# The shared expert of the last feed-forward moved from the gather phase to the sort phase

**Profile.** One profiled execution on the slowest core, in us unless ns is written; L12 is line 12 of the kernel. 1 busy time (PEld: TensorE's weight loads), 2 busy tenths in 40 slices (PEclk: granted clock), 3 DMA queues, 4 the chain that ended last, 5 costly groups with the idle time before them and its releaser, 6 DMA issues. The chain is left out here.

```text
span 2181.5 us, 32140 instructions
## 1 busy us (share of the span) xinstructions
PE 1846.0 (85%) x11320; PEld 1243.4 (57%) x11341; DVE 1269.7 (58%) x2611; ACT 765.0 (35%) x2820; POOL 866.6 (40%) x856
## 2 busy tenths in 40 slices
PE   5998989895899995556999999997899979995695
PEld 4663323333777772225888888885555546664472
DVE  5776999995166647991545554443563235555434
ACT  4772221220256643332333333332111125661240
POOL 4663445542064434550555555553000013331345
PEclk8999999996699996556999999997799969996797
DMA  5000000003110000003000000001000000004253
GB/s 223 2 1 1 0 0 0 0 0 95 54 30 2 1 1 1 0 1 135 2 1 2 2 1 2 1 1 60 0 1 0 1 23 2 1 1 169 87 134 123
DMA packets 20743, 63.27 MB, mean 29 GB/s; under 512 B 4701, under 2 KB 13085, under 8 KB 18261
## 3 DMA queue, kind: packets, MB, share of 16 engines
q1 hardware_dynamic: 16228, 49.41, 6.3%
q0 software_dynamic: 4368, 11.93, 2.1%
HBM read 50.95 MB, written 10.35 MB: 28 GB/s over the span
## 5 line engine op out<-in xcount | busy, mean ns | idle before, releaser
L559 ACT ACTIVATE prb<-ps,nmx 128x128 f32<-128x128 f32 x1024 | 361.6, 376 | 97.9 <-DVE nmx L518 97.6
L553 POOL TENSOR_TENSOR prb<-prb,rden 128x512 f32<-128x512 f32 x256 | 265.9, 1039 | 318.3 <-DVE rden L523 318.2
L1346 POOL TENSOR_TENSOR arena<-arena 96x256 f32<-96x256 f32 x256 | 180.7, 725 | 211.7 <-DVE arena L1370 211.0
L559 ACT ACTIVATION_READ_ACCUMULATOR prb<-ps,nmx 128x1 f32 x1024 | 221.4, 216 | 0.0
L527 DVE COPY prT<-ps 128x512 f32<-128x512 f32 x192 | 130.4, 679 | 115.7 <-PE ps L573 114.3
L518 DVE TENSOR_REDUCE nmx<-ps 128x4 f32<-128x512 f32 x256 | 170.9, 679 | 35.3 <-PE ps L1179 34.1
L1369 DVE TENSOR_TENSOR arena<-ps,C 96x512 f32<-96x512 f32 x128 | 87.2, 682 | 162.2 <-PE ps L1452 162.2
L846 PE MATMUL ps<-arena 128*128 128x512 f32 x256 | 133.9, 647 | 27.2 <-DVE X L964 23.3
L573 PE MATMUL ps<-C,prb 128*128 128x128 f32 x768 | 124.0, 285 | 24.0 <-POOL prb L553 13.1
L846 PE MATMUL ps<-arena,xnT 128*128 128x512 f32 x256 | 130.2, 632 | 13.2 <-DVE X L964 9.4
L2068 PE MATMUL ps<-arena 128*128 128x512 f32 x256 | 121.4, 619 | 4.7 <-DVE arena L2205 4.3
(11 more groups left out here) (334 smaller groups left out, 3645.9 us busy)
## 6 DMA issues: line engine op xcount, KB each, us to landing
y_rows<-prb SPq DMA_DIRECT2D x47, 128.0 KB, 1.8
arena<-in_ctx_pairs SPq DMA_DIRECT2D x4, 1024.0 KB, 7.9
arena<-in_w3gu SPq DMA_DIRECT2D x1, 4096.0 KB, 13.0
X<-in_x SPq DMA_DIRECT2D x1, 2048.0 KB, 9.3
arena<-in_w0r SPq DMA_DIRECT2D x1, 2048.0 KB, 14.4
arena<-in_w0e SPq DMA_DIRECT2D x1, 2048.0 KB, 19.0
arena<-in_w1o SPq DMA_DIRECT2D x1, 2048.0 KB, 13.0
arena<-in_w1q SPq DMA_DIRECT2D x1, 2048.0 KB, 23.5
```

What stands on the lines that cost most here:

```text
L553: pool.tensor_tensor(PR[k % 2][:, heads(b), :], PR[k % 2][:, heads(b), :], cols(rden[:, heads(b)], P), ALU.mult).then_inc(S["nrm"], 1)
L559: t = act.activation(PR[k % 2][:, h, :], ps[:, b, (h % 4) * P:(h % 4 + 1) * P], ACT.Exp, bias=nmx[:, h:h + 1], accum_out=sums[:, h:h + 1])
L1346: pool.tensor_tensor(qr[:, u, f, :, :], qc[:, u, f, :, :], qs[:, u, 1 - f, :, :], ALU.add).then_inc(S["qs"], 1)
```

**Timings so far.**

| what | value |
|---|---|
| median of 3 executions | 2187.43 us (2185.8 to 2188.16) |
| the profiled execution's own time | 2184.95 us |
| its span in the profile | 2181.5 us |
| sort, 2002.5 to 2035.0 us: busy DVE, PE, ACT, POOL | 27.07, 4.76, 3.50, 0.00 us |
| granted TensorE clock in that stretch | 0.50 |
| blocks of experts, 2035.0 to 2128.5 us: PE busy, clock | 87.49 us, 0.96 |
| gathers back, 2128.5 to 2181.5 us: busy POOL, PE, DVE | 31.02, 26.23, 23.57 us |
| an ACT operation of 128x512 out of PSUM (L2586) | 0.60 us |
| a POOL TENSOR_TENSOR of 128x512 f32 in SBUF (L553, mean) | 1039 ns |

**Task.**

```python
x = hidden_states.reshape(-1, 256)
scores = sigmoid(x @ gate_w)
_, selected = top_k(scores + expert_bias, 2)
top_scores = take_along_axis(scores, selected, axis=1)
top_scores = top_scores / (top_scores.sum(-1, keepdims=True) + 1e-20)
shared = silu(x @ shared_gate_w) * (x @ shared_up_w) @ shared_down_w   # F = 128
routed = sum over e of comb[:, e] * (silu(x @ gate[e]) * (x @ up[e]) @ down[e])
return shared + routed          # and the layer adds it to x
```

**Change tried.** The four groups of the shared expert are computed in the first block, beside the sort. PE computes groups 0 and 1's gate and up and group 0's down ahead of the counts, and the rest between the counts and the slots. ACT makes the Silu, copies the up product to SBUF (SU), and copies the down product to SBUF (SY) in two halves; POOL multiplies and adds to X. The mark operation of ACT stands behind all of it. The loops over groups are taken out of the second block.

```diff
                     route_pool(pool, S)
+                    for i in range(GROUPS):
+                        pool.wait_ge(S["su"], i + 1)
+                        if i >= 2:
+                            pool.wait_ge(S["o"], i - 1)
+                        pool.wait_ge(S["sil"], i + 1)
+                        pool.tensor_tensor(HT[:, i % 2, :], SU[:, i % 2, :], SG[:, i % 2, :], ALU.mult).then_inc(S["h"], 1)
+                        for k in range(2):
+                            pool.wait_ge(S["so"], 2 * i + k + 1)
+                            t = GT * i + 2 * k
+                            pool.tensor_tensor(X[:, t:t + 2, :], X[:, t:t + 2, :], SY[k].rearrange("p (t n) -> p t n", t=2), ALU.add).then_inc(S["xo"], 1)
...
                     act.activation(warm[:, :], warm[:, :], ACT.Silu).then_inc(S["warm"], 1)
+                    for i in range(GROUPS):
+                        act.wait_ge(S["g"], i + 1)
+                        if i >= 2:
+                            act.wait_ge(S["h"], i - 1)
+                        act.activation(SG[:, i % 2, :], ps[:, 0, :], ACT.Silu).then_inc(S["sil"], 1)
+                        act.wait_ge(S["u"], i + 1)
+                        act.activation(SU[:, i % 2, :], ps[:, 1, :], ACT.Copy).then_inc(S["su"], 1)
+                        act.wait_ge(S["o"], i + 1)
+                        for k in range(2):
+                            if i:
+                                act.wait_ge(S["xo"], 2 * i - 1 + k)
+                            act.activation(SY[k], ps[:, 2 + k, :], ACT.Copy).then_inc(S["so"], 1)
                     places_act(act, S, Z)
...
                     route_pe(pe, S, XN, XT, gw, TILES)
-                    places_pe(pe, S, Z)
+                    def shared(i):
+                        x = [XT[:, c, GT * i:GT * i + GT, :].rearrange("p t s -> p (t s)") for c in range(KC)]
+                        if i:
+                            pe.wait_ge(S["su"], i)
+                        for j, sig in enumerate((S["g"], S["u"])):
+                            for c in range(KC):
+                                t = pe.matmul(ps[:, j, :], sgu[:, c, j * FF3:(j + 1) * FF3], x[c], start=(c == 0), stop=(c == KC - 1))
+                            t.then_inc(sig, 1)
+
+                    def lowered(i):
+                        pe.wait_ge(S["h"], i + 1)
+                        if i:
+                            pe.wait_ge(S["so"], 2 * i)
+                        for k in range(GT):
+                            t = pe.matmul(ps[:, 2 + k // 2, (k % 2) * D:(k % 2 + 1) * D], HT[:, i % 2, k * P:(k + 1) * P], sdn, start=True, stop=True)
+                        t.then_inc(S["o"], 1)
+
+                    pe.wait_ge(S["wb"], 96)
+                    pe.wait_ge(S["lgs"], 4)
+                    shared(0)
+                    shared(1)
+                    lowered(0)
+                    places_counts_pe(pe, S, Z)
+                    for i in range(1, GROUPS):
+                        if i + 1 < GROUPS:
+                            shared(i + 1)
+                        lowered(i)
+                    places_slots_pe(pe, S, Z)
...
                     result(NB - 1)
                     for i in range(GROUPS):
-                        dve.wait_ge(S["sil"], i + 1)
-                        dve.tensor_tensor(HT[:, i % 2, :], ps[:, 7, :], SG[:, i % 2, :], ALU.mult).then_inc(S["h"], 1)
-                        dve.wait_ge(S["o"], i + 1)
-                        for k in range(GT):
-                            t = dve.tensor_tensor(X[:, GT * i + k, :], ps[:, 2 * (k // 2), (k % 2) * D:(k % 2 + 1) * D], X[:, GT * i + k, :], ALU.add)
-                        t.then_inc(S["xo"], 1)
-                        dve.wait_ge(S["xo"], i + 1)
                         for k in range(GT):
                             t = GT * i + k
                             dve.wait_ge(one_of(G, "yg", t % 4), 32 * (t // 4 + 1))
```

More of the change, by code:

```diff
@@ L1963, in places_act, with places_counts_pe @@
             act.activation(Z.marks[:, :, 0, :], Z.blocks, ACT.Copy, scale=table("part")).then_inc(S["mrk"], 1)
-        def places_pe(pe, S, Z):
+        def places_counts_pe(pe, S, Z):
             pe.wait_ge(S["hot"], 1)
@@ L1969, in places_pe, with places_slots_pe @@
             pe.matmul(ps[:, 7, 0:TILES * E2], ones, flat, start=True, stop=True).then_inc(S["cnt"], 1)
+        def places_slots_pe(pe, S, Z):
             pe.wait_ge(S["slt"], 1)
@@ L2404, in layer3_ffn @@
             S = sems("f3", "" + ROUTE + " dve w w2 wb ex g u sil h o xo warm xd hot cnt blk slt mrk own tok ids "
-                           "bT xb bu bs bh hT hTs by yc yd0 yd1 yd2 yd3 cm1 cmb")
+                           "bT xb bu bs bh hT hTs by yc yd0 yd1 yd2 yd3 cm1 cmb su so")
             A = Arena()
@@ L2427, in layer3_ffn @@
             SG = kfold[:, :].rearrange("p (k s) -> p k s", k=2)
-            HT = A.take(2 * GN).rearrange("p (k s) -> p k s", k=2)
             assert A.at <= keep + TILES * D
+            HT, SU = (b.rearrange("p (k s) -> p k s", k=2) for b in (rT[:, :, :].rearrange("p k s -> p (k s)"), Arena(ARN - 2 * GN).take(2 * GN)))
+            SY = [kcur[:, :], vcur[:, 0:2 * D]]
+            GROUPS = TILES // GT
             YB = prb[:, :, :].rearrange("p h t -> p (h t)")[:, 0:4 * D].rearrange("p (u n) -> p u n", u=4)
@@ L2481, in _ @@
                         st(dve.tensor_tensor(share[:, j, :], share[:, j, :], m1, ALU.mult))
-            GROUPS = TILES // GT
             with nc.Block() as block:
@@ L2544, in _ @@
                     down(NB - 1, owner.pop(NB - 1))
[L2546 to L2556, removed]
-                        for k in range(GT):
-                            t = pe.matmul(ps[:, 2 * (k // 2), (k % 2) * D:(k % 2 + 1) * D], HT[:, i % 2, k * P:(k + 1) * P], sdn, start=True, stop=True)
-                        t.then_inc(S["o"], 1)
                 @block.scalar
@@ L2583, in _ @@
                     folded(NB - 1)
-                    for i in range(GROUPS):
-                        act.wait_ge(S["u"], i + 1)
-                        act.activation(SG[:, i % 2, :], ps[:, 6, :], ACT.Silu).then_inc(S["sil"], 1)
                 @block.vector
```

**Effect.** The edit cost 0.8% of the run time.

| | before | after |
|---|---|---|
| median | 2186.61 us (4 executions, 2185.74 to 2188.16) | 2204.18 us (4 executions, 2203.11 to 2205.98) |
| ratio, 95% interval | | 1.008 (1.0063 to 1.0098) |
| profiled execution, own time / span | 2184.95 / 2181.5 us | 2204.84 / 2202.7 us |

A forecast was written before the change was run, and what follows sets the result against it. The prediction took DVE's sort to bound the stretch gaining work and POOL's gathers the stretch losing it, with the added work not hidden. It summed 2187.4 + 13.2 - 0.6 = 2200.0 us, range 2191 to 2214.

The forecast's parts named there:

- the added work: Shared expert beside the sort in the first block: not hidden, moves everything behind it by 13.2 us.
- Taking it out of the last part gives 0.6 us: Second block: the shared expert hides under 32 POOL gathers, 38.8 of 39.3 us, so removing it returns about 0.6 us.
- The counts come 3 us late: PE ahead of the counts: groups of about 5.2 and 3.6 us, down 2.0, wait 1; counts near 2014.5 us.
- the prediction's walk: Step-by-step timing of the moved work through PE, ACT and POOL: slot matmuls done at 2044 us instead of 2031.
- A serial round of 8 to 9 us, since ACT holds the next Silu back: After the counts: down, two ACT copies, Silu, copy, next gate and up run serially, 8 to 9 us a round.
- The last down product ends near 2038.7 us, the marks start at 2040, the whole shift is 13 us: End of sort: after the last down, two copies and marks take 1.59 us, slot matmuls 2.7; everything behind moves 13 us.
- Half clock throughout, 30 us: PE clock staying at half throughout: the same walk gives about 30 us; given little weight, no chance of its own.
- The strongest way to not slower: the rounds overlap and fit under DVE's 15 us: PE's 13 us behind the counts fit under DVE's 15 before 2028 us: 2186.8 us; chance within 0.2% was 0.08.

**Why the prediction was right.**

Predicted was 2200 us (2191 to 2214), slower; measured 2204.18 us. The main cause is the one that was named: the shared expert was moved from a place where it hid under POOL's gathers to one where it forms a serial chain through PE, ACT and POOL, 44 us long beside a sort of 33 us, and with the sort's own marks and slot matmuls behind it. From the exponential of the router's logits to the first gather, which is the sort, the kernel took 51.46 us after and 33.08 before. With the marks and slot matmuls put ahead of the last down product 12.4 of these 18.4 us stayed and 5.9 went; with the shared expert left out the stretch took 33.14 us. The forecast of the time lay in its range although the added work was priced too low, 13.2 us for the 18.4.

- **Taking it out of the last part gives 0.6 us.** Right within what can be told: the gathers back went from 39.33 to 38.93 us. With the shared expert left out wholly the kernel took 0.9997 of before (0.9984 to 1.0009), so nothing that can be measured was to be gained there. PE's 26 busy microseconds in that part had filled time in which everything waited for gather starts 1.25 us apart.
- **The counts come 3 us late.** Right for DVE, and there by an offset. PE started the count matmuls 4.1 us later behind the exponential than before (12.75 us in place of 8.66), not 3.2, since the first group's gate and up took 6.69 us, not 5.2 (granted clock 0.55, near the lower level, 1.2 GHz). The counts themselves then ran at a clock of 1.00 and took 1.0 us, not the 2.1 of before, so that DVE copied them at 13.81 us, before at 10.78. DVE's lateness was not on the path, as DVE later waited 9.2 us for the slot matmuls; the first down product ended 1.0 us later than the prediction's walk had it, and that is in the chain.
- **A serial round of 8 to 9 us, since ACT holds the next Silu back.** Measured 7.6 us from down product to down product for the first, as ACT's copies follow each other at 0.49 us, and 9.3 us for the second, whose gate and up took 5.40 us at a clock of 0.68. As a term it was real but not the last word: with ACT making Silu and copy a group ahead and the additions kept, a round took 6.2 us and the kernel still 2203.73 us.
- **The last down product ends near 2038.7 us, the marks start at 2040, the whole shift is 13 us.** This is the term that was mis-sized. The sort grew by 18.4 us, and the marks started 5.0 us later behind the exponential than the walk had them. Two things that the walk left out are the largest. POOL's two additions of the third group took 3.90 + 1.96 = 5.86 us where two of the same operation undisturbed take 2.5: 3.3 us, because DVE ran its slot operation (4.42 us) and the one behind it beside them. And the last down product, after 7.80 us of idle PE, ran at a granted clock of 0.50 and took 3.78 us, not 2.0: 1.8 us. Together 5.1 us, but that this is just the miss is chance. The late first down (1.0 us), the slow gate and up of the last group (5.40 us, not 3.6) and POOL's undisturbed operation (1.26 us, not the 1.04 that the walk took from another line, with a broadcast input) add about 3.5 us more, and hand-overs quicker than walked gave about as much back.
- **Half clock throughout, 30 us.** Did not come: the clock was 1.00 from 2012.6 to 2018.0 and from 2020.2 to 2025.6 us. It was lower behind longer waits of PE: 0.68 in the gate and up behind 2.15 us, 0.50 in the down product behind 7.80 us.
- **The strongest way to not slower: the rounds overlap and fit under DVE's 15 us.** With ACT a group ahead and POOL's additions left out, this nearly came: 2189.98 us, 1.0019 of before. It needs both: ACT ahead alone gave 0.45 us, the additions left out alone 4.9 us, both 14.2 us. With the additions kept, the shorter rounds only brought more of them beside DVE's slot operation: the last down product then waited 10.34 us for POOL.

That the marks stood behind the chain is shown by putting marks and slot matmuls ahead of the last down product: 2197.58 us, the sort 5.9 us shorter. The rest of the loss stays as long as the chain is longer than the sort, since in that kernel the block ends with POOL's last addition.

The hold-up between DVE and POOL has a page that states it: the Trainium skill, SBUF — State Buffer, section "Who interferes with whom", says that a DVE instruction with two SBUF inputs, or a copy, cast or tensor_scalar in a 2-port mode, contends with a GpSimd instruction (with two inputs, only one that reads SBUF), that the one that comes second blocks until the first has finished, and that a tensor_reduce never does on trn2. This case's traces agree: a cast of 0.18 us took 1.19 beside a POOL operation, a DVE product of 128x256 with two SBUF inputs 1.31 in place of 0.42, POOL's addition 3.90 in place of 1.26, while DVE's reduction right behind that product took 0.42 us at 2021.90 us under a POOL operation that ran from 2021.55 to 2023.00 us.

**What to carry to other kernels.**

Before work is moved beside a busy engine "because the others are idle there", walk the moved work as one chain with its hand-overs and compare its length with the stretch, not each engine's busy time with its idle time: here PE was idle for 28 us and DVE was the only busy engine, and yet a chain of 44 us did not fit into 33. Small steps of the old stage that others wait for (the marks, 1.59 us) belong ahead of the moved work in an engine's order. And POOL work beside DVE work on SBUF costs both: look in the trace for short DVE operations that end together with POOL's.

**What was not expected of the hardware.**

- A wait for the other engine's hold on SBUF shows inside a duration and not as idle time: 0.18 us casts recorded with 1.19 us, an addition of 1.26 us with 5.44 us. A busy share of DVE or POOL taken from such a stretch is too high (DVE 34.45 us busy in the sort after, 27.07 before, in the same 52 instructions).
- The same first gate and up products took 6.69, 6.66 and 6.69 us in three traces and 5.13 and 5.08 us in two others; granted clock 0.55 (after) against 0.72 (with both edits), and 0.50 in all of them in the 2.5 us ahead of the exponential. So the clock rose at different points. The two short ones are of the two kernels in which ACT runs a group ahead, an edit that changes nothing ahead of these products; whether the point differs between kernels or only between executions, one trace of each does not tell.
